# Pairing the later expert tiles of a routed feed-forward layer, with the expert's weights copied to fixed places

### What does this kernel compute?

```python
x = _layernorm(x + attention_block(x))          # with W1, W2 of 128x512 and 512x128 inside
logits = x @ gate_w                             # [2048, 8]
mult, sel = _sparse_mixer_routing(logits)       # the two best experts of each row, and their shares
w = jnp.sum(mult[:, :, None] * (sel[:, :, None] == jnp.arange(E)[None, None, :]), axis=1)
h = jax.nn.silu(jnp.einsum('th,ehf->etf', x, w1)) * jnp.einsum('th,ehf->etf', x, w3)
out = jnp.einsum('etf,efh,te->th', h, w2, w)    # E = 8, h = 128, f = 512
x = _layernorm(x + out)
```

### What does the change do?

The 31 later tiles become 12 pairs of 256 rows and 7 single tiles of 128. A pair belongs to one expert. For a pair the roles in the products with w1 and w3 are swapped: a 128x128 block of the weight is what TensorE holds, and the 256 transposed rows stream past it, the product comes out already transposed, and `turn_hidden` is not called. Each pair's weights (high and low halves) are first copied within SBUF to the `staged` areas, one transfer per half pair. The layout of the split weights changes for this (expert, half, w1 or w3, column), and the single tiles read it with a two-piece pattern. One load brings 256 rows of a pair. The table that names expert and row of each slot is worked out for pairs and singles; register values are read several at once; the result is read back in eight transfers in place of four; the order lists of the early part, where GpSimd now stores the early tiles, and the counts of filler matmuls are new; each expert's padding is twice as long.

```diff
-REGION = T + P
+REGION = T + 2 * P
+PAIRS = 12
+SINGLES = TILES - 2 * PAIRS
+SLOTS = PAIRS + SINGLES - EARLY
+PW = 2 * P
...
-HALF = E * F // 2
+HALF = E
...
-        ewh = [sb(f"ew{n}_high", [P, E * F], F32R) for n in (1, 3)]
+            ew = sb("ew", [P, 2 * E, 2, PW], stack=raw)
+        parts = sb("ew_parts", [P, 2, 2 * E, 2, PW], F32R)
+        ewh, ewl = parts[:, 0, :, :, :], parts[:, 1, :, :, :]
...
+            phid = db("pair_hidden", [P, 2, FC * PW])
+            psil = db("pair_sigmoid", [P, 2, CW])
+            staged = [[db(f"staged{2 * b + h}", [P, 2, F], F32R) for h in range(2)] for b in range(2)]
+            pxh, pxl = (db(n, [P, 2, PW], F32R) for n in ("pair_high", "pair_low"))
...
+            def load_rows(r, u):
                 sp.dma_start(xs[:, u, :], xs_dram[bass.ds(r, P), :]).then_inc(xs_in[u], 16)
+            def load_pair(k, r):
+                u = pair_unit(k) % UNROLL
+                sp.wait_ge(ys_out[u], pair_unit(k) // UNROLL * 16)
+                sp.wait_ge(ys_out[u + 1], pair_unit(k) // UNROLL * 16)
+                sp.dma_start(xs[:, u:u + 2, :],
+                             xs_dram[bass.ds(r, PW), :].rearrange("(k p) d -> p k d", p=P)).then_inc(xs_in[u], 16)
+            def stage(k, h, up):
+                if k >= 2:
+                    sp.wait_ge(s["pb_psum"], 2 * (k - 2) + h + 1)
+                flat = parts.rearrange("p n a m f -> p n (a m f)").bitcast(F32)
+                sp.dma_start(staged[k % 2][h][:, :, :].bitcast(F32), flat[:, :, bass.ds(up + h * F, F)]).then_inc(
+                    staged_in[k % 2 * 2 + h], 16)
+            def values(t, n0, n1, most):
+                return nc.values_load_multi_w_load_instructions(t[0:1, n0:n1], engines=[mybir.EngineType.SP], min_val=0,
+                                                                max_val=most)[1]
             sp.wait_ge(s["table_ready"], 1)
+            row = values(row_of, 0, EARLY, XS_ROWS - P)
...
+            stage(0, 0, up[0])
+            stage(0, 1, up[0])
             sp.wait_ge(s["fill_out"], 16)
             sp.wait_ge(s["pads_out"], 16 * E)
             sp.wait_ge(routed[1], 16 * TOPK * TC * (CH - EARLY_CHUNKS))
-            for i in range(UNROLL, TILES):
-                sp.wait_ge(ys_out[i % UNROLL], i // UNROLL * 16)
-                load_tile(i, i % UNROLL)
+            load_pair(0, row[0])
+            stage(1, 0, up[1])
+            load_pair(1, row[1])
+            stage(1, 1, up[1])
+            for k in range(2, PAIRS):
+                if k % 4 == 0:
+                    row = values(row_of, EARLY + k, EARLY + k + 4, XS_ROWS - PW)
+                    up = values(up_of, EARLY + k, EARLY + k + 4, (E - 1) * 2 * F)
+                load_pair(k, row[k % 4])
+                stage(k, 0, up[k % 4])
+                stage(k, 1, up[k % 4])
+            row = values(row_of, column_at(EARLY), EARLY + SLOTS, XS_ROWS - P)
+            for i in range(EARLY, SINGLES):
+                u = unit(i) % UNROLL
+                sp.wait_ge(ys_out[u], unit(i) // UNROLL * 16)
+                load_rows(row[i - EARLY], u)
             for u in range(UNROLL):
                 sp.wait_ge(ys_out[u], 16 * len(range(u, TILES, UNROLL)))
-            for c in range(0, CH, 2):
-                sp.dma_start(yab_chunk(c), y_chunk(c)).then_inc(y_in[c], 16)
+            for c in range(CH):
...
+            def a_pair_xs(k):
+                act.wait_ge(s["pxs_psum"], k + 1)
+                nc.scalar.copy(pxh[:, k % 2, :], pair_turned).then_inc(s["pxsh_ready"], 1)
+            def a_pair_silu(k, h):
+                act.wait_ge(s["pa_psum"], 2 * k + h + 1)
+                nc.scalar.activation(psil[:, h, :], pair_a(h)[:, :], ACT.Silu).then_inc(s["psil_done"], 1)
...
+            def of_expert(t, m, up):
+                return t.rearrange("p a m f -> p (a m f)")[:, bass.ds(up, 2 * F)].rearrange(
+                    "p (h m f) -> p h m f", h=2, m=2)[:, :, m, :]
+            def product(acc, xh, xl, m, up, start, stop):
+                wh, wl = of_expert(ewh, m, up), of_expert(ewl, m, up)
                 nc.tensor.matmul(acc, xh, wh, start=start, stop=False)
                 nc.tensor.matmul(acc, xh, wl, start=False, stop=False)
...
+            def turn_pair(k):
+                u = pair_unit(k) % UNROLL
+                if k >= 1:
+                    pe.wait_ge(s["pxsl_ready"], k)
+                else:
+                    pe.wait_ge(s["xsl_ready"], EARLY)
+                pe.wait_ge(xs_in[u], pair_loads(k) * 16)
+                for t in range(2):
+                    mm = nc.tensor.transpose(bank[4][:, t * P:(t + 1) * P], xs[:, u + t, 0:D], ident)
+                mm.then_inc(s["pxs_psum"], 1)
+            def pair_product(acc, m, k, h, done):
+                for j in range(2):
+                    out = acc[:, j * PW:(j + 1) * PW]
+                    part = staged[k % 2][h]
+                    wh, wl = (part[:, n, m * PW + j * P:m * PW + (j + 1) * P] for n in range(2))
+                    nc.tensor.matmul(out, wh, pxh[:, k % 2, :], start=True, stop=False)
+                    nc.tensor.matmul(out, wh, pxl[:, k % 2, :], start=False, stop=False)
+                    mm = nc.tensor.matmul(out, wl, pxh[:, k % 2, :], start=False, stop=True)
+                mm.then_inc(s[done], 1)
+            def pair_up(k, h):
+                pe.wait_ge(s["pxsl_ready"], k + 1)
+                pe.wait_ge(staged_in[k % 2 * 2 + h], (k // 2 + 1) * 16)
+                if k >= 1:
+                    pe.wait_ge(s["phid_ready"], 2 * k - 1 + h)
+                else:
+                    pe.wait_ge(s["hid_ready"], EARLY - 1 + h)
+                pair_product(pair_a(h), 0, k, h, "pa_psum")
+                pair_product(pair_b(h), 1, k, h, "pb_psum")
+            def pair_down(k, wcol):
+                pe.wait_ge(s["phid_ready"], 2 * k + 2)
+                pe.wait_ge(s["ys_ready"], pair_unit(k))
+                for t in range(2):
+                    for f in range(FC):
+                        o = f * PW + t * P
+                        mm = nc.tensor.matmul(bank[7][:, t * P:(t + 1) * P], phid[:, k % 2, o:o + P],
+                                              ew2[:, bass.ds(wcol + f * D, D)], start=(f == 0), stop=(f == FC - 1))
+                mm.then_inc(s["po_psum"], 1)
...
+            pcol = values(wcol_of, EARLY, EARLY + PAIRS, (E - 1) * F)
+            for k in range(1, PAIRS):
+                pair_up(k, 0)
+                pair_down(k - 1, pcol[k - 1])
+                if k + 1 < PAIRS:
+                    turn_pair(k + 1)
+                else:
+                    turn_xs(EARLY)
+                pair_up(k, 1)
...
+            for i in range(EARLY, SINGLES + 2):
+                if i < SINGLES:
+                    first(i, ups[i - EARLY])
+                if i + 1 < SINGLES:
                     turn_xs(i + 1)
-                if i < TILES:
-                    second(i, cols[i])
-                if i <= TILES:
+                if i < SINGLES:
+                    second(i, ups[i - EARLY])
+                if i == EARLY:
+                    pair_down(PAIRS - 1, pcol[PAIRS - 1])
...
+            def v_pair_xs(k):
+                dve.wait_ge(s["pxsh_ready"], k + 1)
+                nc.vector.tensor_tensor(pxl[:, k % 2, :], pair_turned, pxh[:, k % 2, :].bitcast(F32),
+                                        ALU.subtract).then_inc(s["pxsl_ready"], 1)
+            def v_pair_gate(k, h):
+                dve.wait_ge(s["psil_done"], 2 * k + h + 1)
+                dve.wait_ge(s["pb_psum"], 2 * k + h + 1)
+                nc.vector.tensor_tensor(phid[:, k % 2, h * CW:(h + 1) * CW], psil[:, h, :], pair_b(h)[:, :],
+                                        ALU.mult).then_inc(s["phid_ready"], 1)
+            def v_pair_out(k):
+                u = pair_unit(k) % YS
+                dve.wait_ge(s["po_psum"], k + 1)
+                nc.vector.tensor_copy(ys[:, u:u + 2, :], pair_out.rearrange("p (k d) -> p k d", k=2)).then_inc(s["ys_ready"], 2)
...
```

More of the change, by code:

```diff
@@ L75 @@
[L75 to L78, removed]
+    ("attend", 3), ("turn", 1), ("turn", 2), ("project", 1), ("norm1_turn", 0), ("residual", 2), ("up0", 0),
[4 rows of a table added]
@@ new lines @@
+    ("up3", 3), ("route", 1), ("count", 0), ("down", 3), ("gate_turn", 2), ("gate", 2), ("route", 2),
+    ("rows", 0), ("gate_turn", 3), ("rows", 1), ("first", 0), ("second", 0), ("gate", 3), ("rows", 2),
+    ("hidden", 0), ("first", 1), ("third", 0), ("second", 1), ("route", 3), ("rows", 3), ("hidden", 1),
+    ("first", 2), ("second", 2), ("rows", 4), ("first", 3), ("third", 1), ("second", 3), ("rows", 5),
+    ("hidden", 2), ("first", 4), ("first", 5), ("rows", 6), ("second", 4), ("third", 2), ("second", 5),
@@ L79 @@
+    ("hidden", 3), ("hidden", 4), ("rows", 7), ("first", 6), ("second", 6), ("third", 3), ("hidden", 5),
+    ("third", 4), ("first", 7), ("third", 5), ("hidden", 6), ("second", 7), ("third", 6), ("pair_rows", 0),
```

(222 more changed lines are left out.)

119 lines of the change are left out of this document (65 added, 54 removed), and 32 rows, old and new, of tables (ACT_ORDER, DVE_ORDER, PE_ORDER).

### Where does the old version spend its time?

The page is one execution under the profiler, slowest core; times in us unless marked ns, Lnnn a source line. Parts: engine busy times, 40 slices in busy tenths (PEclk is TensorE's granted clock), DMA queues, the critical chain, the costliest instruction groups (busy, mean ns, idle before and its releaser), DMA issues.

```text
span 241.7 us, 4938 instructions
## 1 busy us (share of the span) xinstructions
PE 215.9 (89%) x1402; PEld 180.7 (75%) x1402; DVE 136.1 (56%) x512; ACT 122.1 (51%) x255; POOL 84.6 (35%) x92
## 2 busy tenths in 40 slices
PE   0789998999989987899979999999999999999780
PEld 0677697586858786777758888888888888878480
DVE  3066979966683879387423653334444433437583
ACT  2137767758787344743524444554444445453053
POOL 8080800000027671777751333333333333333000
PEclk9999999999999988999997999999999999999997
DMA  6989970000001111423321111111121111001913
GB/s 130 231 269 387 322 205 0 3 1 0 3 7 50 47 55 38 103 62 101 100 74 40 56 45 46 44 45 48 44 56 58 46 44 44 24 22 41 322 51 143
DMA packets 19240, 20.56 MB, mean 85 GB/s; under 512 B 2912, under 2 KB 13152, under 8 KB 19216
## 3 DMA queue, kind: packets, MB, share of 16 engines
q1 hardware_dynamic: 15568, 14.06, 20.3%
q0 software_dynamic: 2528, 4.96, 6.6%
q10 hardware_dynamic: 1120, 1.25, 1.5%
HBM read 13.52 MB, written 6.73 MB: 84 GB/s over the span
## 4 chain that ended last, share of the span: by engine, by line
PE 62%; DVE 9%; DMA 9%; issue 6%; POOL 6%; ACT 4%; ACTq 1%; SPq 0%; DVEq 0%; POOLq 0%
PE bank L659 12%; PE bank L596 6%; PE bank L598 6%; PE bank L597 6%; PE bank L730 6%; PE bank L647 6%; POOL routed_rows L840 6%; PE bank L719 4%; DMA bq<-in_L_attn_bq 3%; PE bank L809 3%; PE bank L559 2%; DMA yab<-routed_results 2%; DMA routed_results<-xbo,xs 2%; PE bank L728 2%; ACT rows L476 2%
## 5 line engine op out<-in xcount | busy, mean ns | idle before, releaser
L847 POOL DMA_INDIRECT routed_results<-xbo,xs x39 | 37.7, 967 | 65.6 <-DVE xbo L1043 63.9
L840 POOL DMA_INDIRECT routed_rows<-rows,dest x32 | 31.3, 978 | 57.1 <-DVE dest L1110 48.6
L659 PE MATMUL bank<-ew,xbo 128*128 x312 | 42.1, 278 | 0.8 <-DVE xbo L1043 0.6
L436 ACT ACTIVATE qT<-bank 128x512 f32<-128x512 f32 x39 | 23.4, 599 | 35.8 <-PE bank L598 34.5
L659 PEld LDWEIGHTS bank<-ew,xbo 128*128 128x128 f32 x312 | 38.6, 194 | 2.4 <-issue 2.2
L596 PE MATMUL bank<-ew_high,xs_high 128*128 x78 | 37.4, 479 | 1.5 <-DVE xs_low L1030 0.8
L1030 DVE TENSOR_TENSOR xs_low<-bank,xs_high 128x128 fp32r<-128x128 f32 x39 | 11.4, 291 | 39.3 <-PE bank L598 32.3
L442 ACT COPY xbo<-bank 128x512 f32<-128x512 f32 x39 | 22.8, 585 | 20.0 <-PE bank L647 18.7
L598 PE MATMUL bank<-ew_high,xs_low 128*128 x78 | 31.1, 398 | 0.0
L597 PE MATMUL bank<-ew_low,xs_high 128*128 x78 | 30.9, 396 | 0.0
L1039 DVE TENSOR_TENSOR qT<-qT,bank 128x512 f32<-128x512 f32 x39 | 26.4, 679 | 5.1 <-PE bank L598 4.8
(11 more groups left out here) (174 smaller groups left out, 345.8 us busy)
## 6 DMA issues: line engine op xcount, KB each, us to landing
ew<-in_L_ffn_w SPq DMA_DIRECT2D x2, 2048.0 KB, 11.1
xs<-routed_rows SPq DMA_DIRECT2D x39, 65.0 KB, 1.9
x<-in_L_attn_x SPq DMA_DIRECT2D x4, 256.0 KB, 7.0
yab<-routed_results SPq DMA_DIRECT2D x2, 512.0 KB, 6.5
yab<-routed_results ACTq DMA_DIRECT2D x2, 512.0 KB, 7.0
out<-fin SPq DMA_DIRECT2D x4, 256.0 KB, 2.5
routed_results<-xbo,xs POOLq DMA_INDIRECT x39, 2.3
routed_rows<-fill SPq DMA_DIRECT2D x8, 65.0 KB
```

What stands on the lines that cost most here:

```text
L436: nc.scalar.activation(sil[:, i % 2, :], a_bank(i)[:, :], ACT.Silu).then_inc(s["sil_done"], 1)
L659: mm = nc.tensor.matmul(out_rows, hidT[:, b, f * P:(f + 1) * P], ew[2][:, bass.ds(wcol + f * D, D)], start=(f == 0), stop=(f == FC - 1))
L840: nc.gpsimd.indirect_dma_start(xs_dram[:, :], bass.IndirectOffsetOnAxis(dest[:, n, k:k + 1], 0), rows[:, n, k, :], None).then_inc(routed[c ...
L847: nc.gpsimd.indirect_dma_start(y_dram[:, :], bass.IndirectOffsetOnAxis(xs[:, u, D:D + 1].bitcast(I32), 0), ys[:, u % YS, :], None).then_in ...
```

### What were the times without the change?

| | |
|---|---|
| median of 3 runs | 243.59 us (243.54 to 244.34) |
| the profiled execution's own time | 243.48 us |
| its span in the profile | 241.7 us |
| TensorE matmul busy, whole span | 215.9 us (89%) |
| TensorE weight loads busy | 180.7 us (75%) |
| VectorE, ScalarE, GpSimd busy | 136.1, 122.1, 84.6 us |
| mean TensorE clock granted | 0.981 of full |

### Did it help?

Slower: a run takes 6.2% more time than it did.

The changed kernel took 258.69 us (median of 4 runs, 257.33 to 259.11) against 243.56 us for the kernel before: a ratio of 1.062 with a 95% interval of 1.056 to 1.068, or 15.1 us more. Ratios here leave out executions more than about 1.5% above the fastest of the same kernel, while medians are over all of them, so the two can differ by a few tenths of a per cent.

A forecast was written before the change was run, and what follows sets the result against it. TensorE alone was taken to set the pace in the later tiles; 243.6 us less 9 for pairs, less 1 for the read-back, plus 1 for the later start gave about 234.5 us, range 230.5 to 240.5.

The forecast's parts named there:

- 243.6 - 9 - 1 + 1: Whole kernel: 243.6 us before, 9 saved by pairs, 1 by read-back, 1 lost at first pair; about 234.5 us.
- The start of the pairs: Before the first pair: the longer table and first staged copies can hold it back by 1 to 2 us.
- A pair at 4.8 to 5.0 us: Later tiles: a pair replaces two tiles of 5.66 us, saving 0.65 to 0.9 us; 12 pairs save 8 to 10.5 us.
- The strongest rival: Pairs: 24 fp32r weight loads of 0.19 us show, 6.6 us per pair, ending near 254 us; slower overall had chance 0.09.
- The copies of weights stay hidden: Pairs: copies bring 1 MB per pair, at most 5.5 us, less expected; two pairs of lead hide it.
- The read-back in smaller parts: At the end: splitting the 4.91 us read-back into chunk-sized halves lets the first rows mix about 1 us sooner.

### Why was the prediction wrong?

It forecast 234.5 us (230.5 to 240.5) and the kernel took 258.7.

**The main cause.** TensorE's queue reads its register values in groups, and a group stops TensorE once the work queued ahead of it has run. With the reads made one by one again, and nothing else, the changed kernel took 244.1 us in place of 258.7; the kernel before with nothing but its reads grouped took 258.3 in place of 243.1. Each value costs one register operation and an assertion, grouped or not, and in a group one comes every 0.25 us. No matmul that stands behind the group starts before the last of them, not even one that needs none of the values: at 102.6 us the gate's transposes, which use no register, stood until 106.28. One read between two tiles hides behind the matmuls already queued. Groups of 16, 12 and 14 left 3.67, 2.24 and 4.86 us idle.

The Trainium skill, page "Advanced Engine Details and Errata", section "Sequencer and Instruction Queues", says that engine instructions go into a queue while control instructions start executing in microcode. The first half agrees with the single reads, which hide behind queued matmuls. The section adds that other engine instructions can be read and queued meanwhile; here none of those behind a group started before its last value was read, and whether they had been queued no trace here shows.

**The step that failed** is the sum, 243.6 - 9 - 1 + 1. It had no term at all for the grouped reads, which stand at three places in TensorE's stream and which the account of the change names; the kernel before has the same operation 39 times at full speed, and that hid its price.

**The clock behind the gap was missing too.** After the reads ahead of the singles, six wide products, one transpose and w2's products for the last pair took 6.0 us (208.63 to 214.63) at a granted clock of 0.51 in its first five (209 to 214 us), the lower level of 1.2 GHz; with single reads the same work took 3.2 us (194.17 to 197.38) at full clock. So the last group cost 4.9 us of idle time and 2.8 us of slow work.

**The start of the pairs** was to slip by 1 to 2 us; it slipped by 12.9 us (124.67 to 137.58). With single reads on TensorE's queue 5.8 of them come back, 1.2 of which lie before the first read. The first early tile's rows were loaded 3.9 us later with the new orders (98.2 us against 94.3). An estimated 3 us of that is slow clock in the dense part: eight wide products took 6.42 us at a granted clock of 0.57, behind waits of 1.23 and 0.97 us, and four took 1.73 us at full clock before. Further on, the table for the late tiles was ready at 129.2 us in place of 112.6, and after it SP read 8 values (2.7 us) and issued two copies before the first rows. With the reads single on both TensorE's and SP's queue and with the orders of before, the start still lay at 131.8 us. Between the first early tile and the first pair TensorE was idle for 6.9 us in place of 2.8: 3.4 us where reads stand, two per tile, in place of 0.7, and 3.4 us for VectorE, which has the longer table to work out, in place of 1.0. How much of those last 7 us is the table, the second value per tile, the slow clock or the copies no run separated.

**A pair at 4.8 to 5.0 us** was right: 4.88 us, 0.78 us under two tiles at 2.83. The strongest rival, that 24 weight loads would show and bring 6.6 us per pair, fell: a load and a product of 256 columns together passed every 0.12 us, a product of 512 columns 0.23 us. The Trainium skill, page "TensorE: Matmul & The Clock Gate", section "Back-to-back issue gap", gives 262 cycles for an isolated product of 256 columns, an estimated 0.109 us at 2.4 GHz; the trace is 0.011 us above it. The late stage, from the first late tile's transpose to the third-last result, gained about what was claimed once nothing stopped it: 82.9 us with single reads, and 81.7 us with the orders of before as well, against 91.1 before the change.

**The copies of weights stay hidden** was nearly right: each 512 KB copy took 4.0 us from issue to landing, the transfer engines were busy for 0.68, and 4.6 us came back when 20 of the 24 copies were left out (3.9 if each kernel is held against the kernel before of its own session). The sum had nothing for that. In the chain of the changed kernel there is a scatter of results that took 5.47 us, and the pair's rows, whose buffer it held, landed late, 0.9 us after TensorE ran dry; with the 20 copies left out TensorE had no gap from 148 to 190 us.

**The read-back in smaller parts, to let the end start 1 us sooner,** brought nothing: its first part took 4.87 us in place of 4.91, and the end 25.9 us in both.

The outcome adds up from the spans of one profiled execution each, 15.5 us apart: +12.9 us ahead of the first pair, +2.6 in the late stage (8.2 gained by the pairs with single reads, 10.8 lost when the reads are grouped), nothing at the end.

### What carries over to other kernels?

A register read costs time in the engine's own queue, and what matters is where it stands: keep reads single and put each between blocks of queued work, above all on the engine that sets the pace. An operation that the profile of before shows for free is free in its place; when a change moves or gathers it, price it as if nothing hid it, and add the slow clock behind any gap of TensorE. Two changes of opposite sign in one diff hide each other, so take the cheap-looking one out by itself before judging the large one.

### What did the runs show of the hardware?

- A load from the table into one register took 0.31 us and one for 7 to 12 values 0.63 to 1.07 us, but each value then takes 0.15 us for the register operation and 0.02 us for the assertion; in a group one came every 0.25 us, the gaps included. Grouping saves on the loads alone.
- Grouping 39 reads in an otherwise unchanged kernel cost 15.2 us, with 11.5 us of idle time at the groups (1.0 us of it stood there before); the clock granted right behind the longest gap was 0.54 of full.
- A product that streams its 512 columns as two pieces of 256 still passed every 0.23 us.
